# One shared up product moved behind the experts, one batch's ranks moved from GpSimd to VectorE

**Trace summary.** One profiled execution on the slowest core, in us unless ns is written; L12 is line 12 of the kernel. 1 busy time (PEld: TensorE's weight loads), 2 busy tenths in 40 slices (PEclk: granted clock), 3 DMA queues, 4 the chain that ended last, 5 costly groups with the idle time before them and its releaser, 6 DMA issues.

```text
span 378.2 us, 6773 instructions
## 1 busy us (share of the span) xinstructions
PE 325.0 (86%) x2211; PEld 234.5 (62%) x2211; DVE 235.9 (62%) x670; ACT 162.6 (43%) x283; POOL 189.2 (50%) x241
## 2 busy tenths in 40 slices
PE   3149799698879999888887979999999999999964
PEld 1036565465545656564553458888888888888852
DVE  5756987385667877763657675454544555553376
ACT  5101066354535565557711135444444444453062
POOL 7874022114356787678577524544555545555200
PEclk9999999798989999999999999999999999999989
DMA  4899997839350517993992258999999643421595
GB/s 144 255 279 254 256 327 239 254 129 232 120 181 33 179 38 234 400 402 135 335 368 96 89 173 280 303 314 330 327 307 311 180 136 109 123 68 49 186 423 183
DMA packets 41716, 83.04 MB, mean 220 GB/s; under 512 B 6520, under 2 KB 31105, under 8 KB 40649
## 3 DMA queue, kind: packets, MB, share of 16 engines
q1 hardware_dynamic: 24080, 53.37, 43.6%
q10 hardware_dynamic: 12032, 16.08, 13.8%
q0 software_dynamic: 5568, 13.16, 9.2%
HBM read 54.03 MB, written 30.65 MB: 224 GB/s over the span
## 4 chain that ended last, share of the span: by engine, by line
PE 61%; DMA 14%; DVE 11%; ACTq 4%; issue 4%; POOL 4%; SPq 1%; ACT 1%; DVEq 1%; POOLq 0%
PE score L1342 8%; PE b L1222 6%; PE b L1256 6%; PE score L1346 5%; PE score L1240 5%; PE b L1360 4%; PE score L1360 4%; DVE mx L982 4%; PE b L1330 4%; PE score L1190 4%; PE score L1361 4%; PE b L1361 4%; DMA y<-routed 3%; ACTq L405 3%; DMA mask_bc<-in_mask 3%
## 5 line engine op out<-in xcount | busy, mean ns | idle before, releaser
L982 DVE TENSOR_REDUCE mx<-b 128x2 f32<-128x512 f32 x128 | 82.8, 684 | 28.7 <-PE b L1222 28.6
L659 POOL DMA_INDIRECT routed<-y_sb,s_idx x66 | 64.2, 972 | 66.0 <-DVE s_idx L1074 37.4
L794 ACT ACTIVATE probs<-score 128x1024 f32<-128x1024 f32 x64 | 65.3, 1024 | 44.0 <-PE score L1240 40.0
L1222 PE MATMUL b<-k_st,q_st 126*128 126x256 f32 x256 | 62.1, 345 | 19.5 <-DMA q_st<-q_parts 12.2
L1222 PEld LDWEIGHTS b<-k_st,q_st 126*128 126x128 f32 x256 | 42.9, 206 | 43.9 <-DVE mx L982 13.0
L622 POOL DMA_INDIRECT slots<-xn,slot_u x48 | 48.4, 1008 | 20.5 <-issue 17.7
L1240 PE MATMUL score<-q_st,k_st 128*128 128x512 f32 x128 | 42.4, 416 | 1.8 <-DMA q_st<-nm 1.8
L1095 DVE SCALAR_TENSOR_TENSOR hs<-th,score 128x256 f32<-128x256 f32 x33 | 13.9, 422 | 47.8 <-ACT th L811 45.2
L1256 PE MATMUL b<-probs,v_pad 128*32 128x256 f32 x512 | 36.2, 403 | 0.9 <-ACT o_sb L788 0.9
L1342 PE MATMUL score<-xe,w_sb 128*128 128x128 f32 x264 | 34.9, 276 | 0.3 <-ACT xe L804 0.3
L1342 PEld LDWEIGHTS score<-xe,w_sb 128*128 128x128 f32 x264 | 32.2, 192 | 0.6 <-issue 0.5
(11 more groups left out here) (176 smaller groups left out, 530.7 us busy)
## 6 DMA issues: line engine op xcount, KB each, us to landing
w_sb<-in_w_pair SPq DMA_DIRECT2D x32, 736.0 KB, 6.8
slots<-prod ACTq DMA_DIRECT2D x16, 536.0 KB, 4.7
rows<-slots SPq DMA_DIRECT2D x32, 268.0 KB, 5.1
y<-routed SPq DMA_DIRECT2D x8, 768.0 KB, 8.8
k_st<-k_parts SPq DMA_DIRECT2D x32, 128.0 KB
q_st<-q_parts ACTq DMA_DIRECT2D x28, 128.0 KB
k_parts<-high SPq DMA_DIRECT2D x8, 256.0 KB, 3.1
routed<-y_sb,s_idx POOLq DMA_INDIRECT x66
```

The source lines that it names most:

```text
L659: pool.indirect_dma_start(out=routed, out_offset=bass.IndirectOffsetOnAxis(ap=s_idx[:, at:at + 1], axis=0), in_=y_sb[:, y_ring(e, i), :], ...
L794: act.activation(probs[:, p % 4, 0:1024], score[p % 2][:, :], ACT.Exp, scale=1.0 / ROOT).then_inc(exp_done, 1)
L982: dve.tensor_reduce(mx[:, b % 2, :, h % 2 * HP + h // 2], bank[a_bank[a]].rearrange("p (c s) -> p c s", c=TC), AX.X, ALU.max).then_inc(max ...
L1222: last = mm(bank[a_bank[a]][:, c * T:(c + 1) * T], q_st[b % 3][0:AROWS, h % 2 * HP + h // 2, c * P:(c + 1) * P], k_st[b % 3][0:AROWS, h // ...
```

**Timings so far.**

| quantity | value |
|---|---|
| median of three runs | 383.08 us (377.35 to 384.18) |
| the profiled execution's own time | 379.97 us |
| its span | 378.2 us |
| mean granted TensorE clock | 0.976 of full |
| PE busy | 325.0 us (86%) |
| DVE, POOL, ACT busy | 235.9, 189.2, 162.6 us |
| chain of waits: PE, DMA, DVE, POOL | 61%, 14%, 11%, 4% |
| last shared up product (eight matmuls of L1190) | 215.26 to 218.93 us |
| PE busy in 240 to 350 us | 110.0 us of 110 |
| last expert product ends | 347.9 us |
| `ranks_at_once` of batch 5 on DVE (L359 to L363) | 180.79 to 182.54 us |
| `rows` loads issued in 205 to 232 us, issue to landing | 4.3, 4.8, 5.3 us (least, median, most) |

**Task.**

```python
x = x + tanh(g_xattn) * attention(layernorm(x), ctx, mask, Wq, Wk, Wv)   # 16 heads of 8
h = layernorm(x)
probs = softmax(h @ gate_w.T)
topk_w, topk_idx = top_k(probs, 6)                 # weights divided by their sum
routed = sum over the 6 chosen e of w_e * (silu(h @ experts_w1[e].T) @ experts_w2[e].T)
g, u = split(h @ shared_gate_up.T, 2)              # 2 x 352 columns
shared = (silu(g) * u) @ shared_down.T
x = x + tanh(g_ffn) * (routed + shared)
```

**Modification.**

`RANKS_ON_POOL` falls from 5 to 4. So batch 4's ranks are formed by VectorE (`ranks_at_once`, one copy, one compare, one reduction) and no longer by GpSimd (one copy, six compares, three additions); the same constant also chooses the batch's steps in the stream: its router goes from step 125 to 124, its place product from step 133 to 130, in front of batch 5's `back` step at 131 and no longer behind it. `shared_up(5)` moves behind the experts' loop on TensorE, its tanh and its `s_h` on ScalarE and VectorE behind theirs, and it uses banks 3 and 4. The wait for `s_h` ahead of the experts' first transposes goes. At the end batch 1's down product comes first, and those of batches 4, 6, 7 wait for the late piece.

```diff
--- before.py
+++ after.py
@@ -248,7 +248,7 @@
             p = pair_at(a)
             return (p - 3) // 2 if p >= 3 and p % 2 == 1 and (p - 3) // 2 < NG else None
 
-        RANKS_ON_POOL = 5
+        RANKS_ON_POOL = 4
         events = {}
         for j, a in ((2, 5), (3, 7), (4, 20), (5, 22), (6, 34), (7, 36)):
             events.setdefault(a, []).append(("proj", j, 0))
@@ -334,7 +334,7 @@
             return w_sb2[:, slot, i * WE + W1:(i + 1) * WE]
 
         def up_bank(j):
-            return 3 + 2 * (j % 2)
+            return 3 + 2 * (j % 2) if j < 2 * SC - 1 else 3
 
         def down_bank(b):
             number, half = {0: (1, 0), 2: (1, 1), 4: (2, 0), 6: (2, 1), 7: (4, 0), 1: (7, 0), 3: (6, 0), 5: (0, 0)}[b]
@@ -821,9 +821,10 @@
                 act.wait_ge(summed, n + 1)
                 act.activation(x_sb[:, ON_PE[n], :], down_bank(ON_PE[n]), ACT.Copy).then_inc(mixed[1], 1)
 
-            for j in range(2, 2 * SC):
+            for j in range(2, 2 * SC - 1):
                 shared_tanh(j)
             experts(act, [(L_X, take_x), (L_S1, tanh), (0, take_y)])
+            shared_tanh(2 * SC - 1)
             act.wait_ge(plan_done, 1)
             n_over = act.value_load(plan[0:1, 2 * NOV:2 * NOV + 1], min_val=0, max_val=NOV)
             for r in range(4):
@@ -1052,8 +1053,7 @@
                 c = dve.value_load(plan[0:1, NOV + i:NOV + i + 1], min_val=0, max_val=B)
                 last = find(i, c * E + e)
             last.then_inc(over_at, 1)
-            for j in range(4, 2 * SC):
-                shared_hidden(j)
+            shared_hidden(4)
 
             over_e, over_lim = [], []
 
@@ -1100,6 +1100,7 @@
                 last.then_inc(hs_done, 1)
 
             experts(dve, [(L_S1, hidden), (L_X, indices)], load_plan)
+            shared_hidden(2 * SC - 1)
             n_over = dve.value_load(plan[0:1, 2 * NOV:2 * NOV + 1], min_val=0, max_val=NOV)
             for r in range(4):
                 dve.wait_ge(y_out[r], 16 * ((TILES - r + 3) // 4))
@@ -1315,9 +1316,7 @@
             begins(0)
             shared_up(4)
             make_plan(0)
-            shared_up(5)
             pe.wait_ge(lim_done, 1)
-            pe.wait_ge(sh_done, 2 * SC - 1)
 
             def transpose_rows(e):
                 r = e.r % RR
@@ -1336,6 +1335,8 @@
                 pe.wait_ge(xe_done, e.v + 1)
                 if not first(e, 2):
                     pe.wait_ge(hs_done, e.v - 1)
+                else:
+                    pe.wait_ge(sh_done, 2 * SC - 1)
                 h = bank[3 + e.r % 2]
                 for i in range(2):
                     for k in range(TC):
@@ -1351,7 +1352,7 @@
                 slot = e.r % WR
                 pe.wait_ge(hs_done, e.v + 1)
                 if first(e, 1):
-                    pe.wait_ge(sh_done, 2 * SC)
+                    pe.wait_ge(sh_done, 2 * SC - 2)
                 elif first(e, 2):
                     pe.wait_ge(plan_done, 1)
                 else:
@@ -1363,10 +1364,13 @@
 
             experts(pe, [(L_X, transpose_rows), (L_S1, first_product), (0, second_product)])
             pe.wait_ge(plan_done, 1)
+            shared_up(2 * SC - 1)
             pe.wait_ge(y_done, E)
-            for b in DOWN_ON_DVE:
+            shared_down(ON_PE[0])
+            for n, b in enumerate(DOWN_ON_DVE):
+                if n == 2:
+                    pe.wait_ge(sh_done, 2 * SC)
                 shared_down(b)
-            shared_down(ON_PE[0])
             n_over = pe.value_load(plan[0:1, 2 * NOV:2 * NOV + 1], min_val=0, max_val=NOV)
             pe.wait_ge(y_done, TILES)
             pe.sem_inc(v_s2, 1)
```

**Estimate beforehand.** Each of three places was bound by something else: row loads in front, VectorE's work in the stream, `y6` waits at the end. Terms of 0 to 0.1 gained, 0.3 gained and 0.3 lost summed to about nothing: 382.0 us, range 377.0 to 386.0.

**Effect.** Change in run time: +1.7%.

With the change the kernel took 383.04 us (median of four runs, 380.74 to 384.64) against 380.22 us before (four runs, 374.39 to 384.18). The ratio is 1.0167, with a 95% interval of 1.0117 to 1.0218: slower, by 1.2 to 2.2%, so a loss of just over 2% is not excluded. A second set of runs on one chip, 12 of the changed kernel and 29 of the one before, gave 1.0084 (1.0035 to 1.0133): slower, by 0.4 to 1.3%. The ratios leave disturbed runs out, so a ratio can differ from that of the medians.

A forecast was written before the change was run, and what follows sets the result against it.

The forecast's parts named there:

- The start of the experts hardly moves: Front of the experts: first transposes still need rows, there at 220.5 us, so removing the 3.7 us product gains 0 to 0.1 us.
- A hole of some 5 us stands where the product was: Front of the experts: TensorE left idle some 5 us in the moved product's old place, with no cost in the sum.
- the strongest way to the slower side: First expert pairs: TensorE's clock falls in the hole; with late sums about 391 us; slower by over 2% had chance 0.04.
- The ranks: Stream: the 1.48 us wait for GpSimd goes, VectorE takes on 1.7 us; 0.3 us gained, between 1.5 gained and 1 lost.
- its tokens come later: Stream: batch 4's place work (1.3 us) stands ahead of batch 5's residual, so batch 5's tokens are delayed.
- The late product: Behind the experts: product runs 347.9 to 351.6, sums begin near 360.3; idle times absorb 1.9 us; 0 to 0.7 lost, 0.3 likely.

**Why the prediction was wrong.**

The forecast was no change, at 382.0 us within 377 to 386. The median of 383.04 us lies in that range, but the kernel became slower by more than the scatter of its ratio: 1.0167 (1.0117 to 1.0218), and 1.0084 (1.0035 to 1.0133) in a second set of runs.

**The main cause.** The product of 3.7 us that left the front of the experts had kept TensorE busy while the rows were on their way. Without it TensorE is busy 2.0 us of the six from 216 to 222 us, its granted clock falls to 0.50, and the first pair of experts runs at 1.2 GHz (0.50 of full) until about 227 us. From the first expert product to the last it takes 128.6, 128.6 and 129.0 us in the three traces that have the hole, and 126.1 to 126.3 us in the five that have not: 2.5 us. The times agree. The changed kernel stands at 1.0084 (1.0035 to 1.0133), and with eight matmuls that nobody reads put into the hole at 1.0018 (0.9984 to 1.0052). With batch 4's ranks left on GpSimd the same filling leads from 1.0039 (0.9985 to 1.0093) to 0.998 (0.9936 to 1.0024). Each pair differs by 0.6 to 0.7%, 2.2 to 2.5 us of the 376 us of the kernel before. The kernels of the first pair ran on one chip in one set, and the medians of all their runs are 381.38 and 377.31 us; those of the second pair ran on two chips. The intervals of each pair overlap, so what settles the cause is that both pairs, and eight traces out of eight, say the same.

The Trainium skill, "TensorE: Matmul & The Clock Gate", Part 1, puts it as "the default state is throttled, and activity releases the throttle". The trace of the changed kernel agrees: granted clock 1.00 at 218 to 220 us, 0.50 at 222 to 226 us after the stretch with little work, and 1.00 again at 228 to 230 us, with TensorE busy without a gap from 222 us on.

**The second cause.** The ranks on VectorE cost time as well: alone they gave 1.0108 (1.0054 to 1.0163) and 1.0055 (1.0013 to 1.0097), and with the hole filled, where the first experts run at full clock, the kernel with the ranks on VectorE has 1.0018 and the one without 0.998. These are 0.4% to 1.1%, 1.4 to 4 us.

**The sum of the pieces.** Between fixed points of the traces the front gained about 1.3 us, the experts lost 2.5 us, the end lost 0.9 us, and the ranks lost at least 1.1 us (each is worked out below). As an estimate that makes 3.2 us or 0.9% lost, where the second set of runs has 0.84%. The same pieces give 2.1 us or 0.6% lost for the moved product alone (0.39% measured), 0.7 us or 0.2% lost for the changed kernel with its hole filled (0.18%), and 0.4 us or 0.1% gained for the filled hole with the ranks on GpSimd (0.2%). The 1.67% of the first set, from four runs of each kernel, is more than these pieces explain.

Step by step:

- *"The start of the experts hardly moves", 0 to 0.1 us gained, since the rows land 4.3 us after their issue.* The start did hardly move from one trace to the other (first expert product at 222.00 us before and 221.47 us after), but by luck, and the reason was wrong. The transposes start 3.2 us after the issue, so the rows were there 1.1 us earlier than said. Then the first product waits 1.49 us for the `s_h` of the piece before, which VectorE forms from 219.86 us on, behind its reads of the plan. The fourth up product ahead of the plan ran at half clock in this trace (3.49 us for four matmuls) and at full clock in the trace before (1.96 us), which hid the gain. Traces with the same clock there have to be compared, from the end of the last place computation on VectorE to the first expert product. With that up product at full clock it is 16.0 us before and 14.6 us in the two kernels with the filled hole; with it at 1.2 GHz it is 17.4 and 17.5 us with the ranks alone, and 16.2, 16.2 and 16.3 us in the three traces with the hole. So the front gained 1.2 to 1.4 us, not 0 to 0.1: the transposes no longer wait for `s_h`.
- *"A hole of some 5 us stands where the product was", and the fall of the clock in it was left as the strongest way to the slower side, at about 391 us.* This is the step that failed. The hole was counted as free in the sum, which put its cost at nothing. The mechanism named as a rival came in every trace with the hole, and only its price was too high: 2.5 us between the first and the last expert product, not the 8 us or so that 391 us asked for. It belonged in the sum.
- *The ranks: 0.3 us gained, between 1.5 gained and 1 lost.* The sign was wrong. That "its tokens come later" was right: they were ready 4.8 us after the start of TensorE's last product for batch 5's residual, where the kernel before had them after 4.1 us. The wait of 1.48 us for GpSimd's ranks became one of 1.66 to 1.68 us for these tokens in four of the five traces with the ranks on VectorE, and late maxima of VectorE added 0.5 to 0.8 us of short waits for TensorE. ScalarE makes the exponentials of the attention in 64 pairs. From the 51st pair to the 64th, the two kernels with the ranks on VectorE and the full clock throughout took 21.5 and 21.8 us, and the two with the ranks on GpSimd 20.4 us (before) and 19.5 us. So the traces show 1.1 us or more lost, just past the 1 us of the forecast.
- *The late product: the sums start 1.9 us later, of which 0 to 0.7 us reach the end, 0.3 us likely.* The sums did start 1.9 us later (12.2 us behind the last expert product, not 10.3). The term was too small: from the last expert product to the end of the span four of the five kernels with the late product took 31.0 to 31.5 us, the fifth 30.5 us, the three without it 29.8, 30.1 and 30.4 us, on average 0.9 us more. In the changed kernel the last load of `y6` was also waited for, 1.32 us, so not all of this is the late start of the sums.

What stays open: which half of the ranks' change costs the time. The trace points to the order (place work ahead of batch 5's residual), since GpSimd idled 6 to 10 us ahead of the late tokens, but the steps and the engine were never changed apart. The timed loss of the ranks (0.4% to 1.1%) is also up to 3 us more than the 1.1 us of the traces; a low clock right behind that wait (between 172 and 182 us) stood in three of the five traces with the ranks on VectorE and in one of three with them on GpSimd. With it, the stretch of exponentials took 22.9, 23.0 and 26.1 us against 22.5 us; the trace with 26.1 us also waited 2.76 us for a load of the attention's operands. These are too few traces to say whether it makes up the rest.

**What to carry to other kernels.**

Work that TensorE does while it would wait anyway is not free to take away: here it held the clock for the work behind the wait, and taking it away cost 2.5 us. Before moving such work, write down how long TensorE would then be idle, price the first microseconds behind the gap at 1.2 GHz, and put that into the sum. Matmuls that nobody reads, put back into the gap, test it in one run. And before two traces are compared stage by stage, look whether the same product ran at the same clock in both: here an up product that took 1.5 us longer at half clock hid a gain of about 1.3 us. And when work moves to another engine, follow what its new place in that engine's order pushes back: here the next batch's tokens, for which an idle engine was then waited for.

**What the runs showed of the hardware.**

- The same instructions can find another clock in another execution. The fourth up product of the shared network ran at 1.2 GHz, in whole or in part, in five of eight traces (3.1 to 3.5 us for its first four matmuls) and at full clock in three (1.96 us). The changed kernel had 3.49 and 3.50 us, and with its hole filled, where the program is the same up to this product, 1.96 us; the moved product alone had 3.14 us, and with the filling 1.96 us. The Trainium skill, "TensorE: Matmul & The Clock Gate", Part 1, calls the slow start of a kernel "run-variable". No run here tests the start of a kernel; the traces show the like for this product in mid-kernel.
- A hole can be more regular than that: the low clock behind the moved product came in all three traces with the hole and in none of the five without it.
- The first `rows` loads of 268 KB were there for TensorE 2.9 to 3.2 us after their issue in the five traces in which it stood ready for them. The landing times that the profile gives around that place differ from trace to trace: at least 4.3 us in the trace before, at least 4.0 us in the first trace of the changed kernel, whose rows were used after 3.2 us, and a median of 3.0 us in its second trace. So the least landing time of one trace was no lower bound for the first load of a burst.
